# Causal attention in units of four heads, with scores from pairs of 32-row tiles and four masked query copies

### Which function is being tuned?

```python
def heads(w, b):
    return (x @ w.T + b).reshape(B, T, 12, 16).transpose(0, 2, 1, 3)
Q, K, V = heads(wq, bq), heads(wk, bk), heads(wv, bv)
QK = jnp.einsum('bhqd,bhkd->bhqk', Q, K) / 4.0
QK = jnp.where(causal, QK, NEG)
A = jax.nn.softmax(QK, axis=-1)
Z = jnp.einsum('bhqk,bhkd->bhqd', A, V)
out = Z.transpose(0, 2, 1, 3).reshape(B, T, 192) @ wo.T + bo
```

### Which lines change?

`attend` now serves causal attention alone, in units of four heads (12 units a stage). Keys keep their place, but a score matmul contracts over one 32-row slice, which holds two heads; the query copy for head 0 or 1 of each slice has the other head zeroed, so there are four copies (two for each of the two 96-partition chunks) where there were twelve. Two successive score matmuls use two different 32-row slices and write two different PSUM banks. The mask is added by two matmuls a unit, still one for two heads. Scores have two buffers of two banks, exponentials two buffers, transposes one bank for near keys and one for far keys (the second 128). VectorE copies the near keys' transposes, ScalarE those of the far keys. PV takes one output bank in place of two. The second layer's queries, keys and rotary buffers lie in the space of three experts' weights, which are loaded late, in place of four.

```diff
 # attend, TensorE
-                    for hh in range(2):
-                        h = 2 * hp + hh
-                        for r0, rn, win in lay.parts(t):
-                            ins = nc.tensor.matmul(S(s)[r0:r0 + rn, hh, 0:lay.width(t)], lay.q(m, t, h, win),
-                                                   lay.k(m, t, h, win), start=(hh == 0 or kind != "causal"),
...
+                    if s >= 2:
+                        pe.wait_ge(exp_ready, s - 1)
+                    q0, n = m * TOKENS + t * P, (t + 1) * P
+                    for r in range(2):
+                        for b in range(2):
+                            c, i = divmod(2 * g + b, 3)
+                            rows = slice(32 * i, 32 * i + 32)
+                            nc.tensor.matmul(S(s)[:, b, r, 0:n], w.Q[rows, 2 * c + r, q0:q0 + P],
+                                             w.K[rows, c, m * TOKENS:m * TOKENS + n], start=(r == 0), stop=False, skip_group_check=True)
+                    for b in range(2):
+                        ins = nc.tensor.matmul(S(s)[:, b, :, t * P:(t + 1) * P], env.ident16[:, :], env.mask16[:, :, :],
+                                               start=False, stop=True, skip_group_check=True)
+                    ins.then_inc(scores_ready, 1)
                 u = s - 2
                 if 0 <= u < U:
+                    t = units[u][1]
                     pe.wait_ge(exp_ready, u + 1)
-                    if u >= 2:
-                        pe.wait_ge(copied, u - 1)
+                    if u >= 1:
+                        pe.wait_ge(copied, u)
+                    if t == 1 and wide[u]:
+                        pe.wait_ge(copied_far, wide[u])
+                    for c in range(t + 1):
+                        for j in range(IN_GROUP):
+                            ins = nc.tensor.transpose(PTb(c)[:, j, :], w.Pr[:, u % 2, j, c * P:(c + 1) * P], ident[:, :])
                     ins.then_inc(turned, 1)
+                u = s - 3
+                if 0 <= u < U:
+                    m, t, g = units[u]
+                    tile = u // GROUPS
+                    pe.wait_ge(copied, u + 1)
+                    if t == 1:
+                        pe.wait_ge(copied_far, wide[u + 1])
+                    if g == 0 and tile >= 1:
+                        pe.wait_ge(O_out, tile)
+                    for c in range(t + 1):
+                        for j in range(IN_GROUP):
+                            h = IN_GROUP * g + j
+                            ins = nc.tensor.matmul(O[32 * j:32 * j + VW, g, :], w.V[:, m * 2 + c, h * w.kv_heads // HEADS, :],
+                                                   w.PT[:, u % 2, c, j, :], start=(c == 0), stop=(c == t))
+                    ins.then_inc(pv_done, 1)
...
 # attend, ScalarE
+                    act.wait_ge(max_ready, s + 1)
+                    if s >= 2:
+                        act.wait_ge(turned, s - 1)
+                    for j in range(IN_GROUP):
+                        ins = nc.scalar.activation(w.Pr[:, s % 2, j, 0:n], S(s)[:, j // 2, j % 2, 0:n], ACT.Exp,
+                                                   bias=w.nmax[:, s % 4, j // 2, j % 2:j % 2 + 1])
                     ins.then_inc(exp_ready, 1)
+                u = s - 2
+                if 0 <= u < U and units[u][1] == 1:
+                    act.wait_ge(turned, u + 1)
+                    if u >= 2:
+                        act.wait_ge(pv_done, u - 1)
+                    nc.scalar.activation(w.PT[:, u % 2, 1, :, :], PTb(1), ACT.Copy).then_inc(copied_far, 1)
...
 # attend, VectorE
+                    nc.vector.tensor_reduce(w.nmax[:, s % 4, :, :], S(s)[:, :, :, 0:n], AX.X, ALU.max, negate=True).then_inc(max_ready, 1)
                 u = s - 2
                 if 0 <= u < U:
                     dve.wait_ge(turned, u + 1)
+                    if u >= 2:
+                        dve.wait_ge(pv_done, u - 1)
+                    nc.vector.tensor_copy(w.PT[:, u % 2, 0, :, :], PTb(0)).then_inc(copied, 1)
...
-                for _ in range(0 if s < 2 else 2 if s >= U or (both and s % 2) else 1):
+                for _ in range(0 if s < 2 else 4 if behind_eps is not None else 3):
...
 # causal_project, VectorE (rope), then ScalarE
-                for _, j in [head for head in dve_heads if head[0] == c]:
-                    chain.free(nc.vector.tensor_scalar(w.Q[:, 6 * c + j, :], src, w.own[:, j:j + 1], None, ALU.mult))
+                chain.free(nc.vector.tensor_scalar(w.Q[:, 2 * c + r, :], src, w.own[:, r:r + 1], None, ALU.mult))
...
-            for c, j in act_heads:
+            for c, r in ((0, 1), (1, 1)) if rope else ((0, 0), (0, 1)):
...
-            act.wait_ge(Q_out, 8)
+            act.wait_ge(Q_out, 2 if rope else 4)
...
-    early = x.stored if x.shared else n - 4
+    early = x.stored if x.shared else n - SPARE_EXPERTS
```

More of the change, by code:

```diff
@@ L32 @@
 BANK = 512
+SPARE_EXPERTS = 3
 MAX_ROW = 48
@@ L1139, in _ @@
             dve.wait_ge(L1.added, 4)
[L1142 to L1198, removed]
@@ L1201, in attend @@
-def attend(nc, env, w, kind, ip, inner, into_x, behind_eps=None, behind_centre=False):
+GROUPS, IN_GROUP = 3, 4
+def attend(nc, env, w, ip, inner, into_x, behind_eps=None):
     R, banks, ident = env.R, env.banks, env.ident
-    lay = Layout(kind, w)
-    HP = HEADS // 2
-    units = [(m, t, hp) for m in range(PAIR) for t in range(lay.tiles) for hp in range(HP)]
+    units = [(m, t, g) for m in range(PAIR) for t in range(2) for g in range(GROUPS)]
     U = len(units)
-    ck = lay.chunk()
+    wide = [sum(t for _, t, _ in units[0:n]) for n in range(U + 1)]
@@ L1213, in attend @@
     with stage(nc, env.names) as (block, sem):
         scores_ready, max_ready, exp_ready = sem("scores_ready"), sem("max_ready"), sem("exp_ready")
[L1215 removed]
+        turned, copied, copied_far, pv_done = sem("turned"), sem("copied"), sem("copied_far"), sem("pv_done")
         normed, o_turned, OT_ready = sem("normed"), sem("o_turned"), sem("OT_ready")
@@ L1220, in ends_tile @@
         def ends_tile(u):
-            return u // HP if 0 <= u < U and u % HP == HP - 1 else None
+            return u // GROUPS if 0 <= u < U and u % GROUPS == GROUPS - 1 else None
         def ends_image(u):
-            return u // (HP * lay.tiles) if 0 <= u < U and (u + 1) % (HP * lay.tiles) == 0 else None
+            return u // (2 * GROUPS) if 0 <= u < U and (u + 1) % (2 * GROUPS) == 0 else None
         def S(u):
-            return banks[:, u % 3, :].rearrange("p (h k) -> p h k", h=2)
@@ L1230, in PTb @@
[L1230 to L1238, removed]
+            return banks[:, u % 2 * 2:u % 2 * 2 + 2, :].rearrange("p b (r k) -> p b r k", r=2)
+        def PTb(c):
+            return banks[:, 4 + c, :].rearrange("p (j q) -> p j q", q=P)
+        O = banks[:, 6, 0:GROUPS * P].rearrange("p (g q) -> p g q", q=P)
@@ L1240, in _ @@
+        OM = banks[:, 7, 0:HEADS * 32].rearrange("p (h d) -> p h d", d=32)
         @block.tensor
         def _(pe):
-            for s in range(U + 10):
+            for s in range(U + 9):
                 if s < U:
-                    m, t, hp = units[s]
-                    if s >= 3:
-                        pe.wait_ge(exp_ready, s - 2)
-                    for hh in range(2):
-                        h = 2 * hp + hh
-                        for r0, rn, win in lay.parts(t):
-                            ins = nc.tensor.matmul(S(s)[r0:r0 + rn, hh, 0:lay.width(t)], lay.q(m, t, h, win),
-                                                   lay.k(m, t, h, win), start=(hh == 0 or kind != "causal"),
[L1254 to L1278, removed]
@@ new lines, in _ @@
+                    m, t, g = units[s]
+                    if s >= 2:
[7 more added lines that the diff above has]
+                                             w.K[rows, c, m * TOKENS:m * TOKENS + n], start=(r == 0), stop=False, skip_group_check=True)
@@ L1279, in _ @@
+                    for b in range(2):
+                        ins = nc.tensor.matmul(S(s)[:, b, :, t * P:(t + 1) * P], env.ident16[:, :], env.mask16[:, :, :],
+                                               start=False, stop=True, skip_group_check=True)
+                    ins.then_inc(scores_ready, 1)
                 u = s - 2
                 if 0 <= u < U:
-                    m, t, hp = units[u]
-                    rows = lay.rows(t)
+                    t = units[u][1]
                     pe.wait_ge(exp_ready, u + 1)
-                    if u >= 2:
-                        pe.wait_ge(copied, u - 1)
@@ L1286, in _ @@
[L1286 to L1289, removed]
-                    ins.then_inc(turned, 1)
-                tile = ends_tile(s - 6)
+                    if u >= 1:
+                        pe.wait_ge(copied, u)
+                    if t == 1 and wide[u]:
+                        pe.wait_ge(copied_far, wide[u])
@@ L1292, in _ @@
+                tile = ends_tile(s - 4)
                 if tile is not None:
-                    m, t, _ = units[s - 6]
```

(151 more changed lines are left out.)

7 lines of the change are left out of this document (3 added, 4 removed).

### Where does the old version spend its time?

How to read it: one execution, slowest core, us unless ns; L and a number is a source line. 1 busy time by engine, 2 the same in 40 slices (tenths; PEclk the granted TensorE clock), 3 DMA queues, 4 the chain that set the end, 5 groups by cost and what they waited for, 6 DMA issues and landing times. The chain is left out here.

```text
span 1378.9 us, 24200 instructions
## 1 busy us (share of the span) xinstructions
PE 1094.4 (79%) x8646; PEld 759.8 (55%) x8647; DVE 586.5 (43%) x1737; ACT 394.4 (29%) x939; POOL 85.5 (6%) x128
## 2 busy tenths in 40 slices
PE   1999999898987989786981499935978977379991
PEld 0676677565554757464561277722745644247771
DVE  5273135415361646476574022225742763412222
ACT  2223313322323534342340133312521531112220
POOL 2000000000000000000002200031000000040003
PEclk9999989999999989897895699977979989579996
DMA  9100000000000000480004111119200000021113
GB/s 236 58 3 3 0 2 3 1 1 2 1 2 1 1 1 1 107 238 1 0 1 112 49 49 46 49 49 216 80 1 0 1 1 1 24 74 49 49 43 100
DMA packets 32136, 57.09 MB, mean 41 GB/s; under 512 B 3557, under 2 KB 28870, under 8 KB 31018
## 3 DMA queue, kind: packets, MB, share of 16 engines
q1 hardware_dynamic: 28856, 48.47, 13.0%
q0 software_dynamic: 3072, 6.30, 1.5%
q10 hardware_dynamic: 114, 1.04, 0.3%
HBM read 41.83 MB, written 13.86 MB: 40 GB/s over the span
## 5 line engine op out<-in xcount | busy, mean ns | idle before, releaser
L1932 PE MATMUL banks<-gu,sxT 96*128 x496 | 178.6, 505 | 0.8 <-issue 0.8
L215 PE MATMUL banks<-xT,weights 96*96 96x512 f32 (+3 forms) x288 | 143.6, 648 | 1.1 <-ACT xT L616 0.9
L1333 ACT ACTIVATE work<-banks,nmax 128x128 f32<-128x128 f32 (+1 forms) x288 | 105.7, 418 | 108.0 <-DVE nmax L1372 107.6
L1993 DVE TENSOR_TENSOR h<-sg,banks 128x384 f32<-128x384 f32 x62 | 34.4, 554 | 237.1 <-ACT sg L1975 226.8
L1932 PEld LDWEIGHTS banks<-gu,sxT 96*128 96x128 f32 x496 | 93.1, 198 | 54.8 <-issue 8.0
L1372 DVE TENSOR_REDUCE nmax<-banks 128x2 f32<-128x256 f32 (+1 forms) x144 | 80.2, 557 | 64.7 <-PE banks L1277 62.4
L1252 PE MATMUL banks<-K,Q 96*128 96x128 f32 (+1 forms) x384 | 85.9, 351 | 11.2 <-PEq L88 11.2
L215 PEld LDWEIGHTS banks<-xT,weights 96*96 96x96 f32 (+3 forms) x288 | 51.9, 188 | 72.2 <-issue 64.7
L688 ACT ACTIVATE work<-banks 98x1024 f32<-98x1024 f32 (+1 forms) x48 | 49.2, 1024 | 107.2 <-PE banks L555 107.2
L1949 PE MATMUL banks<-dn,ehT 128*128 x372 | 72.2, 331 | 9.5 <-ACT y L1981 8.8
L555 PE MATMUL banks<-Q,K 64*98 64x196 f32 (+2 forms) x960 | 71.9, 288 | 9.6 <-ACT work L688 9.5
(11 more groups left out here) (253 smaller groups left out, 1651.7 us busy)
## 6 DMA issues: line engine op xcount, KB each, us to landing
gu<-in_L2f_gu SPq DMA_DIRECT2D x1, 6912.0 KB, 36.5
xin<-slots_in SPq DMA_DIRECT2D x62, 96.0 KB, 1.9
slots_out<-y SPq DMA_DIRECT2D x62, 96.0 KB
gu<-in_L3f_gu SPq DMA_DIRECT2D x1, 5184.0 KB, 28.3
dn<-in_L2f_dn SPq DMA_DIRECT2D x1, 4608.0 KB, 47.5
slots_in<-zeros SPq DMA_DIRECT2D x1, 2976.0 KB, 24.4
dn<-in_L3f_dn SPq DMA_DIRECT2D x1, 2592.0 KB, 34.1
gu<-in_L2f_gu SPq DMA_DIRECT2D x1, 2304.0 KB, 12.9
```

Of the source, the lines that this page charges most:

```text
L215: ins = nc.tensor.matmul(out, lhs(k, rows), rhs(k, rows), start=(k == 0), stop=(k == 1))
L1333: ins = nc.scalar.activation(w.Pr[0:rows, s % 3, hh, 0:lay.width(t)], S(s)[0:rows, hh, 0:lay.width(t)], ACT.Exp, bias=w.nmax[0:rows, s % 4 ...
L1932: ins = nc.tensor.matmul(banks[:, 2 + 2 * par + n, 0:EF], w.sxT[:, par, k, :], w.gu[:, bass.ds(e, 1), k, n * EF:(n + 1) * EF].rearrange("p ...
```

### How long did it take before?

| what | before |
|---|---|
| median time of 3 runs | 1381.74 us (1379.64 to 1384.29) |
| the profiled execution's own time, and its span | 1380.63 us, 1378.9 us |
| TensorE matmul busy | 1094.4 us, 79% of the span |
| TensorE weight load busy | 759.8 us, 55% |
| VectorE busy | 586.5 us, 43% |
| ScalarE busy | 394.4 us, 29% |
| granted TensorE clock, mean | 0.885 of full speed |

### What was predicted before the run?

TensorE was taken to bound the six attend stages. Scores -63, given back +15, projections -5 sum to -53 us, taken as -45 since stage ends and fills do not shrink: 1337 us, 8 in 10 between 1316 and 1364.

### Faster or slower?

Slower: a run takes 1.1% more time than it did.

The changed kernel takes 1402.51 us (median of 10 runs, 1396.06 to 1404.55), the kernel before 1384.79 us beside it (10 runs, 1379.64 to 1396.28): a ratio of 1.0113, 95% interval 1.0085 to 1.0141. The profiled execution took 1402.93 us, its span is 1401.2 us.

What follows compares the result with a forecast made beforehand.

Steps and rivals of the forecast that it cites:

- Scores at half: Six attend stages: neighbouring 32-row score matmuls run two at once, halving 20.9 us a stage; 10.4 us less each, 63 in six.
- Given back: Attend stages: longer four-head hand-over and transposes waiting on one buffer cost 2.5 us a stage, 15 us in six.
- hand-over: Wide four-head unit in attend: maxima about 1.3 us, four exponentials 1.88, ScalarE's far copy 0.685; 3.9 us together.
- The projections: Projections drop eight query copies, 0.67 us each on VectorE; in four rotary ones two precede the keys' rotation; 5 us less.
- The way to slower that was named: Attend: few buffers stop hand-over and TensorE overlapping; 36 wide units each cost 2 us beyond savings; about 1400 us; slower overall 0.07.

### Why was the prediction wrong?

The forecast was 1337 us, faster by 45 us; measured were 1402.5 us against 1384.8 us, a ratio of 1.0113 (1.0085 to 1.0141).

**The main cause: the granted TensorE clock.** The score matmuls on 32 rows leave TensorE at 1.2 GHz for 17 to 24 us at the start of each attend stage, where it was 3.4 to 6.3 us in the kernel before, and what TensorE does there costs up to double (a wide score record 251 ns in place of 133). With the old kernel and nothing changed but the rows of its score matmuls (96 to 32), the time went from 1381 to 1554 us, ratio 1.1214 (1.1145 to 1.1283), and in four stages of six TensorE spent 72 to 74 us of 81 to 83 us at half clock, busy throughout. With the changed kernel and only the first image's scores back on 96 rows, the time was 1380.5 us against 1375.8 us, ratio 0.9997 (0.9959 to 1.0035): the loss was gone. In the six stages the half clock adds some 61 us to TensorE's records, before 20 (an estimate: beyond the mean of the same shape at full clock). The prediction took durations from rows at a clock near full and carried them over, as if the new matmuls would run at the same clock. That step failed. In the changed kernel transposes, values and masks, untouched, cost 28 us more in six stages, and the scores 22 us less.

**Scores at half: right in kind, too large in size.** The prediction halved a busy time of 20.9 us a stage, for a gain of 10.4. At full clock (three stages of a run with five more matmuls ahead of each stage) the scores took 10.3 us, against 18.4 us before, counted from each record's start to the next: a gain of 8.1 us. But the 18.4 us hold the half clock at the start of the stage before. At full clock on both sides a wide record took 133 ns in place of 228 and a narrow one 82 in place of 124, a gain of 6.6 us a stage, 40 us in six. Matmuls of two 32-row slices do run side by side. The Trainium skill says so (TensorEngine Tiling (Array Packing), "Key Properties": different tiles can load weights and multiply in parallel), and the trace agrees, 133 ns against 228. The 20.9 us held some 2.5 us in which the records of the next group already ran: busy times of groups overlap and cannot be taken off a stage as they are.

**Given back: 2.5 us a stage charged, of the right order.** TensorE's idle time grew by 1.2 us a stage in the changed kernel (30.5 us for 23.5 in six), by 1.5 with all scores on 96 rows again, and by 3.3 in the three stages at full clock. Behind the last scores, from the last mask to the stage's end, the change looks larger, 15.0 us on average for 10.6. But of these 4.4 us only 1.0 is idle (26.1 us for 20.1 in six stages); 3.5 are TensorE's work (63.8 for 42.9). That work came ahead of the last scores before, the first image's output projection (L216 below) among it. The timeline of the changed kernel's second stage shows the hand-over behind the last mask (start, duration, instruction, idle time before it):

```profile
564.51 0.39 PE L1194 MATMUL banks<-mask,ident 128*128 128x256 bf16 x2
...
564.94 1.23 DVE L1295 TENSOR_REDUCE nmax<-banks 128x4 f32<-128x1024 f32 x1
...
565.71 0.41 PE L1221 MATMUL banks<-work,V 128*17 128x128 f32 x8
...
566.05 1.57 PE L216 MATMUL banks<-weights,OT 96*128 96x192 f32 x8
...
566.20 1.57 ACT L1260 ACTIVATE work<-banks,nmax 128x256 f32<-128x256 f32 x4 [0.61 <-DVE nmax L1295]
...
567.64 0.61 ACT L1268 ACTIVATE work<-banks 128x512 f32<-128x512 f32 x1
...
568.40 1.06 PE L1207 MATMUL banks<-small,work 128*128 128x128 f32 x8 [0.78 <-ACT work L1268]
...
578.12 0.56 DVE L1306 TENSOR_TENSOR X<-X,banks 128x384 f32<-128x384 f32 x1 [2.56 <-PE banks L216]
```

The hand-over is the one that the prediction named: the last unit's maxima 1.23 us, its exponentials 1.57, and behind them on ScalarE the far copy of an earlier unit, 0.61, together 3.4 us where it estimated 3.9. It is not paid in full: TensorE works at values and projection until 567.62, and then waits 0.78 us for the far copy. Giving the last two units' transposes banks of their own, and issuing them earlier, took the idle time behind the last scores from 26.1 to 21.5 us in six stages, but not the stretch (14.9 us a stage), since the clock fell earlier there. So the single transpose buffer has a part in the waiting, and no run shows what its removal would be worth at the same clock.

**The projections: 5 us expected, none found.** From their first transposes to the first score the four rotary projections sum to about 93 us before and after. The query copies are gone, but VectorE's rotation of the keys waits for TensorE's products, so taking work off VectorE ahead of it moved nothing. The third stage's projection, first line before, then after:

```profile
586.19 0.69 DVE L1477 TENSOR_TENSOR K<-banks,rope 96x512 f32<-96x512 f32 x1 [2.05 <-PE banks L215]
...
600.46 0.69 DVE L1391 TENSOR_TENSOR gu<-banks,rope 96x512 f32<-96x512 f32 x1 [2.44 <-PE banks L216]
...
603.89 0.69 DVE L1391 TENSOR_TENSOR gu<-banks,rope 96x512 f32<-96x512 f32 x1 [1.31 <-PE banks L216]
```

**The way to slower that was named** (two buffers no longer overlap, about 1400 us) gave nearly the right time for a reason that is not the one measured. Its sum, too, holds only if the 2 us in each of 36 units are meant before TensorE's saving is taken off (72 less 53 is 19 us); as worded, 2 us more than the saving, it gives about 1454 us. At full clock the last wide units of a stage of the changed kernel follow each other every 2.5 to 2.7 us, less than the hand-over of 3.4 us alone, so the loop does overlap; at half clock the first image's take 3.96 us, with TensorE busy for 96 to 99% of the half-clock stretch.

**The sum, as measured.** Forecast were 63 us less for the scores, 15 more given back and 5 less in the projections, rounded to 45 us less. Measured, the six stages grew by 16 us: valued at full clock TensorE's work fell by 32 us (its scores by 40, while the rest cost 8 more), its idle time grew by 7, the projections gave nothing, and what half clock adds grew by 41 (all but the idle time and the 16 us are estimates, by the means at full clock). The half clock is what turned a gain into a loss, but it is not all of the miss. The three stages that five matmuls had brought to full clock took 43.1 to 43.9 us, against 49.6 to 50.0 us for the same stages of the changed kernel. With the kernel before valued at full clock too, it is some 42.0 against 43.5 us, so at equal clock the change would be worth about 1.5 us a stage, 9 us in six (an estimate), in place of the 45 us.

### What carries over to other kernels?

Before a bound engine's matmuls are made smaller in rows, read the granted clock of their stretch, and expect that it may not be the same afterwards: a sum of durations holds only at the clock at which they were taken. Full-row matmuls at the start of a stage, and tiles only once the clock is up, kept here most of what the tiles gain, though the kernel as a whole was then only level (and leaves out the selection of a head); tiles from the start lost it. Size a gain from starts to starts at one clock, not from busy times at mixed ones. When units get larger, read the stage's end for idle time as well as for length: here it grew by 4.4 us a stage, of which 1.0 was waiting and the rest work that had moved there.

### What did the runs show of the hardware?

TensorE was busy for 74.40 of 74.43 us in a stretch in which its score matmuls were on 32 rows, and was granted 1.2 GHz throughout; with 96 rows, and nothing else different, the full clock came after 3.4 to 6.3 us, at the same busy share (3.99 of 4.02 us, 6.28 of 6.31). So the busy time that the profile shows does not tell whether the clock will rise; what does stays open. The Trainium skill (TensorE: Matmul & The Clock Gate, "What's actually happening") says that the engine is throttled by default, that activity releases it, and that the clock is set by how busy the engine has been lately. Here the profile's busy share and the granted clock part ways, and the measurement decides.

Once the clock was up, 32-row scores mostly kept it: in the second half of every stage of the changed kernel it was full with TensorE busy for only 83 to 86% of the time. It was not certain: in one of six stages with the first image on 96 rows it fell again for 3.4 us. And five matmuls ahead of a stage were enough in three stages and not in the other three, so such a warm-up is no safe remedy.
